# Edge attention with rows rectified on VectorE and divided on ScalarE, loads one step earlier, and a hint at every loop's back edge

## The chip, the cores and the metric

The kernel runs on one core of a Trainium2 chip. Times are device microseconds (us) of one execution. The core's engines are named as in its profile: PE (TensorE's matmuls) with PEld (its weight loads), DVE (VectorE), ACT (ScalarE), POOL (GpSimd, which here issues the indirect DMAs) and SP (SyncE, which issues the plain DMAs). Each engine works through its own list of instructions in order, and they wait for one another by semaphores.

## The reference, cut to what matters

A graph of 100000 nodes with 128 features and 50000 edges, sorted by `dst`, goes through a two-layer attention network (`_L0_gnn_ref`) and then through an edge attention with a feed-forward block (`_L1_gnn_ref`). The change rewrites the edge attention of the second part; its input is itself a rectified normalisation, so that each gathered row is normalised twice.

```python
h = jnp.maximum(_layernorm(x, axis=-1), 0.0)          # rectified normalisation
x = x + _L1_gnn_ref(h, edge_index, ...)
# inside _L1_gnn_ref, with its own x = h:
h = _layernorm(x, ln1_g, ln1_b)                       # second normalisation
Q, K, V = (h @ WQ.T, h @ WK.T, h @ WV.T)
s_concat = ...                                        # differences of the last 4 columns of x
xi = jax.nn.relu(Q[dst] + K[src] + s_concat @ WS.T)
logits = xi @ w_a
exp_s = jnp.exp(logits - max_per[dst])                # max over the edges of one dst
alpha = exp_s / (denom[dst] + 1e-09)
v_mix = V[src] + xi @ WE.T
z = jnp.zeros_like(x).at[dst].add(alpha[:, None] * v_mix)
z = z * (1.0 + gate)                                  # gate = sigmoid(deg * w_g + b_g)
```

## The kernel before

Six stages run one after the other: a first pass over all nodes in 196 groups of 512 rows, two graph layers over the edges (`gat_first`, `gat_second`), the edge attention (`edge_attention`), the feed-forward pass (`ffn_pass`, 196 groups) and the output (`squeeze_and_out`). The three stages over edges take 98 steps each; a step is 4 edges (`B`) on each of 128 partitions, so 512 edges, and each partition walks along its own run of sorted edges, carrying maximum, sum and weighted rows from edge to edge.

The order of work is written out by hand. Each engine has a list of pieces with a lag, `(lag, function)`, which `run_steps` works off: in iteration n the engine does, for each piece in the order of the list, step n - lag. After a straight head the iterations run in a `Fori` loop of 8 steps a turn (4 where no unroll is given), and the rest is straight again. All engines run their own copy of such a loop and are tied only by semaphores, so an engine may be an iteration or two ahead of another where buffers allow it.

In `edge_attention` a step goes through these pieces. POOL gathers the 4 source rows into `XX` (`fetch`), SP loads the 4 destination rows (`load_old`), and DVE overwrites those that go on with the same `dst` by copies under a mask (`carry`, L1418, with the last row kept in `back_row`, L1425). DVE takes statistics of the 8 rows (`take`, L1437, `take_moments`). ACT centres and rectifies the 8 rows in place, `centre_rows` (L1370: Relu with the negative mean as bias). DVE takes statistics of the result (`centre`, L1454, to `centre_variance`), ACT makes the roots (L1362, L1364), DVE polishes them and scales the last four columns (`polish`, `scale`, L1507, `extras`), ACT scales the rows (`scale_rows`, L1377), PE turns them, ACT applies gain and bias (`affine_rows`), PE projects, ACT rectifies (`relu_xi`), makes the gate (`gate`) and the weighted rows (`weigh`, L1387). DVE does the running maximum (`args_head`, L1528, the first DVE piece of an iteration, then `top` and `args_*`), the running state (`state`, L1564), its denominator (`total`, `inverse`), the division (`divided`, L1584: 512 elements a partition times a broadcast reciprocal) and the gate (`gated`, L1591). POOL writes the rows (`write_rows`, L1270).

`XX` has 8 slots (`DEEP`), and a gather into a slot waits until PE has turned the rows of 8 steps before (`tr_done`).

Of the kernel before, what the change touches and what calls it, by code (L numbers as in the profile page):

```python
# [19 lines left out]
P = 128  # L20
# [3 lines left out]
B = 4  # L24
# [16 lines left out]
def run_steps(eng, count, stages, unroll=SLOTS):  # L41
# [1073 lines left out]
def edge_attention(nc, k):  # L1115
# [9 lines left out]
    K_CENTRE = R + 8  # L1125
    K_SCALE = 7
    K_ARGS = 4 + B
    K_MAIN = B + 4
    K_CARRY = 1 + B
    W = k.W  # L1130
    used = []
    with ExitStack() as ctx, ExitStack() as blocks:
# [9 lines left out]
        def ring(name, n=SLOTS):  # L1142
# [6 lines left out]
        back_row = sb("back_row", [EP, P])  # L1149
        XX = sb("XX", [EP, DEEP, R, P])  # L1150
# [8 lines left out]
        nmean, nmr = sb("nmean", [EP, DEEP, R]), sb("nmr", [EP, DEEP, R])  # L1159
# [13 lines left out]
        den = sb("den", [EP, 2, B])  # L1173
# [6 lines left out]
        old_in, st_out = ring("old_in", DEEP), ring("st_out", DEEP)  # L1180
        (tr_done, hT_ready, mm_done, xi_ready, v_done, lg_done, exp_done, take_steps, centre_steps, roots_ready, logs, gate_steps, scale_steps, args_steps, main_steps,
         carry_steps, init, join_out, gj_arg, gj_steps, gj_exp, passed, loads_passed, u_ready, h_ready, gate_done, gate_ready, weighed, head_clear, head_in, carry_passed) = (
            sem(n) for n in ("tr_done", "hT_ready", "mm_done", "xi_ready", "v_done", "lg_done", "exp_done", "take_steps", "centre_steps", "roots_ready", "logs", "gate_steps",
                             "scale_steps", "args_steps", "main_steps", "carry_steps", "init", "join_out", "gj_arg", "gj_steps", "gj_exp", "passed",
                             "loads_passed", "u_ready", "h_ready", "gate_done", "gate_ready", "weighed", "head_clear", "head_in", "carry_passed"))
# [32 lines left out]
        def _(sp):  # L1218
# [31 lines left out]
            run_steps(sp, NB, [(0, load_index), (3, load_old), (3, load_inner), (10, load_offset), (13, load_out), (15, store_state)], DEEP)  # L1250

        @block.gpsimd
        def _(pool):
# [3 lines left out]
            def fetch(st):  # L1257
                s = st.slot
                pool.wait_ge(idx_in[s], 16 * (st.k + 1))
                need(pool, tr_done, st.m - 7)  # L1260
                stand_alone(pool, passed)
                for t in range(B):
                    gather(pool, XX[:, st.wslot, t], k.x1_t, IB[:, s, t:t + 1], last_row).then_inc(gat[s], 16)
# [19 lines left out]
        def _(pe):  # L1283
            def turn(st):
                pe.wait_ge(h_ready, st.m + 1)
                need(pe, hT_ready, st.m)
                for i, to in enumerate((pS, pD)):
                    for t in range(B):
                        nc.tensor.transpose(to[:, t * EP:(t + 1) * EP], XX[:, st.wslot, i * B + t], k.ident[0:EP, 0:EP])
# [32 lines left out]
            run_steps(pe, NB, [(9, logits), (7, turn), (8, project), (9, values)], DEEP)  # L1322
# [3 lines left out]
        def _(act):  # L1326
# [21 lines left out]
            def gate(st):  # L1348
                act.wait_ge(gate_done, st.m + 1)
                need(act, main_steps, (st.m - 7) * K_MAIN)  # L1350
# [15 lines left out]
            def centre_rows(st):  # L1366

                act.wait_ge(take_steps, (st.m + 1) * K_TAKE)
                for i in range(R):
                    last = act.activation(XX[:, st.wslot, i], XX[:, st.wslot, i], ACT.Relu, bias=nmean[:, st.wslot, i:i + 1])  # L1370
                last.then_inc(u_ready, 1)

            def scale_rows(st):

                act.wait_ge(scale_steps, (st.m + 1) * K_SCALE)
                for i in range(R):
                    last = act.activation(XX[:, st.wslot, i], XX[:, st.wslot, i], ACT.Identity, bias=nmr[:, st.wslot, i:i + 1],  # L1377
# [12 lines left out]
            run_steps(act, NB, [(4, roots), (2, centre_rows), (6, scale_rows), (7, affine_rows), (10, exps), (8, relu_xi), (8, gate), (10, weigh)], DEEP)  # L1390
# [9 lines left out]
        def _(v):  # L1400
            v.memset(ST[:, DEEP - 1], 0.0).then_inc(init, 1)
            v.memset(ex6[:, :, :, :], 1.0).then_inc(init, 1)
            v.memset(back_row[:, :], 0.0).then_inc(init, 1)
# [4 lines left out]
            def carry(t):  # L1408

                def one(st):  # L1410
                    s = st.slot
                    if t == 0:
                        v.wait_ge(old_in[st.wslot], 16 * (st.wk + 1))
                        v.wait_ge(inner_in[s], 16 * (st.k + 1))
# [3 lines left out]
                    c.put(v.copy_predicated(XX[:, st.wslot, B + t], KB[:, s, t:t + 1].to_broadcast([EP, P]),  # L1418
                                            XX[:, st.wslot, B + t - 1] if t else back_row[:, :]))
                return one  # L1420

            def carry_over(st):
                c = ck.at(st.m * K_CARRY, B)
                c.sync()
                c.put(v.tensor_tensor(back_row[:, :], XX[:, st.wslot, R - 1], XX[:, st.wslot, R - 1], ALU.max))  # L1425
                assert c.n == K_CARRY

            def take(i):

                def one(st):  # L1430
# [6 lines left out]
                    c.put(v.bn_stats(bn[:, i], XX[:, st.wslot, i]))  # L1437
                return one

            def take_moments(st):  # L1440
                c = ct.at(st.m * K_TAKE, R)
                c.sync()
                moments(v, c, bn, nmean[:, st.wslot], V[:, st.wslot, 0], tmpm, sign=-1.0)
                assert c.n == K_TAKE

            def centre(i):

                def one(st):
                    c = cc.at(st.m * K_CENTRE, i + 1 if i else 0)
                    if i == 0:  # L1450
                        v.wait_ge(u_ready, st.m + 1)
                        need(v, centre_steps, st.m * K_CENTRE)
                        c.put(v.tensor_scalar(eps2[:, :], V[:, st.wslot, 0], EPS, None, ALU.mult))
                    c.put(v.bn_stats(bnu[:, i], XX[:, st.wslot, i]))  # L1454
# [4 lines left out]
            def centre_sums(st):  # L1459
                c = cc.at(st.m * K_CENTRE, R + 1)  # L1460
# [5 lines left out]
            def centre_mean(st):  # L1466
                c = cc.at(st.m * K_CENTRE, R + 4)
# [4 lines left out]
            def centre_spread(st):  # L1472
                c = cc.at(st.m * K_CENTRE, R + 6)
# [3 lines left out]
            def centre_variance(st):  # L1477
                c = cc.at(st.m * K_CENTRE, R + 7)
# [4 lines left out]
            def polish(i):  # L1483

                def one(st):
                    x, y = V[:, st.wslot].rearrange("p a r -> p (a r)"), Y[:, st.wslot]
                    if i == 0:
                        v.wait_ge(roots_ready, st.m + 1)
                        need(v, tr_done, st.m - 7)
# [12 lines left out]
            def scale(st):  # L1502
                r1, rr = Y[:, st.wslot, 0:R], Y[:, st.wslot, R:2 * R]
# [3 lines left out]
                c.put(v.tensor_tensor(g4[:, st.wslot], XX[:, st.wslot, :, P - 4:P], r1.unsqueeze(2).to_broadcast([EP, R, 4]), ALU.mult))  # L1507

            def extras(st):
                c = cs.at(st.m * K_SCALE, 5)  # L1510
# [56 lines left out]
            def total(st):  # L1567
# [3 lines left out]
                c.put(v.scalar_tensor_tensor(den[:, st.slot % 2], den_in, 1e-9, den_in, ALU.add, ALU.max))  # L1571

            def inverse(st):
                dn = den[:, st.slot % 2]
# [3 lines left out]

            def divided(st):
                s = st.slot  # L1580
# [12 lines left out]

            run_steps(v, NB, [(10, args_head), (12, state(0)), (10, top(0)), (3, centre(0)), (12, state(1)), (10, top(1)), (3, centre(1)),
                              (12, state(2)), (10, top(2)), (3, centre(2)), (12, state(3)), (10, top(3)), (3, centre(3)), (12, total), (10, args_out),
# [834 lines left out]
```

## Time and profile before

| what | us |
|---|---|
| time, median of 3 runs (lowest to highest) | 6289.17 (6284.85 to 6289.87) |
| the profiled execution's own time | 6296.68 |
| its span, first to last instruction | 6294.9 |
| first pass | 62 to 799 |
| `gat_first` | 799 to 1998 |
| `gat_second` | 1998 to 3112 |
| `edge_attention` | 3112 to 4280 |
| `ffn_pass` | 4280 to 5904 |
| `squeeze_and_out` | 5904 to 6294 |

In the rows of the trace, a group of instructions stands as line, engine, operation, output<-inputs, shapes, count, then busy us, mean ns of one, and the engine's idle time just before them with what ended it. In a timeline a row begins with its start and its length in us, and a bracket gives the idle time of the engine before it. "issue" is idle time that no wait of the profile explains. Idle time of an engine that nobody waits for costs nothing.

### The profile page before, as it was taken

How to read it: one execution, taken by the hardware profiler on the slowest of the kernel's cores; microseconds unless marked ns; L12 is line 12 of the kernel's file. 1: busy time of each engine (PE TensorE's matmuls, PEld its weight loads, DVE VectorE, ACT ScalarE, POOL GpSimd, SP SyncE). 2: the span in 40 equal slices, each digit the busy share in tenths (PEclk: the TensorE clock that was granted, in tenths of full speed). 3: DMA queues.
4: the chain of work that ended last, by engine and by line, in shares of the span. 5: the costliest groups of instructions: out<-in, count | busy, mean ns of one | idle time of the engine just before them, and what ended most of it. 6: DMA issues, size and time to landing. Idle time of an engine off the chain costs nothing. (4 is left out here: it accounts for less than half of the span.)

```text
span 6294.9 us, 122405 instructions
## 1 busy us (share of the span) xinstructions
PE 5222.4 (83%) x24185; PEld 3430.6 (54%) x24185; DVE 5191.7 (82%) x22411; ACT 3432.4 (55%) x8453; POOL 3334.7 (53%) x3183
## 2 busy tenths in 40 slices
PE   4999979999996999999478888886999999999400
PEld 2555556666665888888356666663444444444200
DVE  5999957777775888888688888877999999999676
ACT  3666656666663333333199999993455544554200
POOL 1222277777772777777567777763444444444200
PEclk8999989999997888888688888898999999999755
DMA  6999966766663444444233333322222222222599
GB/s 208 357 363 359 366 187 215 214 207 208 207 210 105 144 144 142 142 143 145 78 83 89 89 89 88 88 71 88 95 95 98 97 95 95 98 97 95 218 402 392
DMA packets 781616, 1055.16 MB, mean 168 GB/s; under 512 B 230869, under 2 KB 387196, under 8 KB 781260
## 3 DMA queue, kind: packets, MB, share of 16 engines
q1 hardware_dynamic: 670956, 835.86, 39.5%
q0 software_dynamic: 82080, 164.62, 9.2%
q10 hardware_dynamic: 28224, 51.39, 2.1%
q14 instruction: 310, 2.54, 0.1%
q8 instruction: 46, 0.75, 0.1%
HBM read 494.48 MB, written 573.46 MB: 170 GB/s over the span
## 5 line engine op out<-in xcount | busy, mean ns | idle before, releaser
L1745 PE MATMUL f_pH<-f_hT,F1T 128*128 128x512 f32 x1568 | 706.4, 593 | 0.0
L1751 PE MATMUL f_pF<-f_GT,F2T 128*128 128x512 f32 x1568 | 705.4, 592 | 0.0
L1666 POOL TENSOR_TENSOR f_r<-f_vu,half 128x4 f32<-128x4 f32 x196 | 199.6, 1018 | 792.5 <-DVE f_vu L95 792.5
L507 ACT ACTIVATE g_signs<-g_pF,g_FB 128x392 f32<-128x392 f32 x784 | 454.0, 586 | 273.9 <-PE g_pF L469 269.9
L1778 ACT ACTIVATE f_GT<-f_pH,fb 128x512 f32<-128x512 f32 x784 | 538.8, 687 | 100.7 <-PE f_pH L1745 98.5
L225 POOL DMA_INDIRECT e_XX<-tab_x,e_IB x392 | 418.6, 1068 | 170.4 <-issue 130.5
L2293 POOL TENSOR_TENSOR rstd<-vpe,half 128x4 f32<-128x4 f32 x196 | 205.2, 1047 | 570.6 <-DVE vpe L95 570.6
L225 POOL DMA_INDIRECT g_XS<-tab_xx,g_IB x392 | 405.3, 1034 | 155.0 <-issue 121.9
L1270 POOL DMA_INDIRECT tab_z<-e_O,e_OB x392 | 406.8, 1038 | 149.5 <-issue 146.4
L849 POOL DMA_INDIRECT tab_x<-g_O,g_OB x392 | 405.1, 1034 | 144.7 <-issue 143.2
L225 POOL DMA_INDIRECT g_XD<-tab_xx,g_IB x392 | 411.6, 1050 | 124.0 <-issue 121.6
L1783 ACT ACTIVATE f_fT<-f_pF,c_ffn_b 128x512 f32<-128x512 f32 x196 | 134.7, 687 | 627.5 <-PE f_pF L1751 627.5
L225 POOL DMA_INDIRECT g_XS<-tab_h,g_IB x392 | 406.9, 1038 | 121.8 <-issue 119.1
L1745 PEld LDWEIGHTS f_pH<-f_hT,F1T 128*128 128x128 f32 x1568 | 283.2, 191 | 282.2 <-issue 282.2
L1751 PEld LDWEIGHTS f_pF<-f_GT,F2T 128*128 128x128 f32 x1568 | 282.7, 190 | 281.7 <-issue 281.7
L469 PE MATMUL g_pF<-row_steps,g_begun 128*128 128x393 f32 x784 | 359.6, 542 | 87.7 <-ACT g_raw L509 87.7
L938 ACT ACTIVATE g_ST<-g_MH 128x16 f32<-128x16 f32 x98 | 22.8, 233 | 705.3 <-DVE g_A L1024 705.3
L1377 ACT ACTIVATE e_XX<-e_XX,e_nmr,e_Y 128x128 f32<-128x128 f32 x784 | 310.8, 479 | 0.0
L1662 POOL TENSOR_TENSOR f_r<-f_vpe,half 128x4 f32<-128x4 f32 x196 | 204.2, 1042 | 162.5 <-DVE f_vpe L95 162.5
L1718 DVE TENSOR_SCALAR f_HN<-f_Y,f_mu,f_r 128x128 f32<-128x128 f32 x784 | 262.3, 398 | 18.9 <-issue 17.6
L1319 PE MATMUL e_pL<-c_w_a,e_xiT 128*128 128x1 f32 x784 | 121.8, 276 | 173.2 <-ACT e_xiT L1340 165.0
L1701 DVE TENSOR_SCALAR f_X<-f_X,f_mean 128x128 f32<-128x128 f32 x784 | 261.1, 392 | 1.6 <-POOL f_r L1662 1.2
(476 smaller groups left out, 16109.0 us busy)
## 6 DMA issues: line engine op xcount, KB each, us to landing
tab_xx<-X SPq DMA_DIRECT2D x196, 512.0 KB, 4.7
tab_st<-g_ST SPq DMA_DIRECT2D x196, 272.0 KB, 3.1
X<-in_x SPq DMA_DIRECT2D x196, 256.0 KB, 4.6
tab_h<-H1N SPq DMA_DIRECT2D x196, 256.0 KB, 4.5
tab_x<-X SPq DMA_DIRECT2D x196, 256.0 KB, 4.7
tab_z<-g_zero SPq DMA_DIRECT2D x98, 512.0 KB
f_X<-tab_x SPq DMA_DIRECT2D x196, 256.0 KB, 2.7
f_Z<-tab_z SPq DMA_DIRECT2D x196, 256.0 KB, 2.9
```

The costliest lines, as they stand in the source:

```text
L225: return pool.indirect_dma_start(to, None, table, bass.IndirectOffsetOnAxis(index, 0), bounds_check=last_row, oob_is_err=False)
L469: nc.tensor.matmul(pF[0:EP, 0:T + 1], begun[:, st.slot, t * EP:(t + 1) * EP], k.steps_of[:, :], start=True, stop=True).then_inc(looked, 1)
L507: act.activation(signs[:, i], pF[0:EP, 0:T], ACT.Sign, bias=FB[:, st.wslot, t, 2 + i:3 + i], scale=-1.0, accum_out=raw[:, st.slot, t, i:i ...
L849: pool.indirect_dma_start(out_t, bass.IndirectOffsetOnAxis(OB[:, st.slot, t:t + 1], 0), O[:, st.slot, t], None, bounds_check=last_row, oob ...
L1270: pool.indirect_dma_start(k.z_t[0:N, :], bass.IndirectOffsetOnAxis(OB[:, st.slot, t:t + 1], 0), O[:, st.slot, t], None, bounds_check=last_ ...
L1377: last = act.activation(XX[:, st.wslot, i], XX[:, st.wslot, i], ACT.Identity, bias=nmr[:, st.wslot, i:i + 1], scale=Y[:, st.wslot, R + i:R ...
L1701: c.put(v.tensor_scalar(X[:, s, j], X[:, s, j], mean[:, s, j:j + 1], 0.0, ALU.subtract, ALU.max))
L1718: c.put(v.tensor_scalar(HN[:, p, j], Y[:, s, j], mu[:, s, j:j + 1], r2[:, s, j:j + 1], ALU.subtract, ALU.mult))
L1745: nc.tensor.matmul(pH[c][:, :], k.F1T[:, c], hT[:, st.slot % 2], start=True, stop=True).then_inc(up_done, 1)
L1751: last = nc.tensor.matmul(pF[:, :], k.F2T[:, c], GT[:, st.slot % 2, c], start=c == 0, stop=c == 3)
L1778: act.activation(GT[:, st.slot % 2, c], pH[c][:, :], ACT.Gelu, bias=k.fb1[:, c:c + 1]).then_inc(gelu_ready, 1)
L2293: pool.tensor_tensor(rstd[:, st.slot], vpe[:, st.slot], half[:, 0:J], ALU.pow).then_inc(rstd_ready, 1)
```

## The change

Four things change, the first three in `edge_attention`.

Rows are rectified on DVE: max(x, mean) takes the place of max(x - mean, 0), in one instruction over all 8 rows (`rectify`), out of `XX` into a new buffer `U` of 8 slots. Both differ by the mean alone, which the second normalisation removes; `scale` subtracts it from the last four columns, and scales them in one more instruction (`extras_scaled`). `XX` keeps 4 slots, its gathers wait for `rectify` of 4 steps before, and `carry` reads the last row of the slot before, so that `back_row` and its copy go.

The division moves from DVE (`divided`) to ACT (`divide`, 4 instructions of 128 elements with the reciprocal as scale).

All later pieces, the loads of SP's small tables among them, have a lag that is smaller by one, since the trip to ACT for centring is gone; `gated` and `write_rows` keep theirs.

`run_steps`, which all loops use, asks for a hint at the back edge: one instruction more at the head of each loop, on every engine.

```diff
-    with eng.Fori(0, turns) as i:
+    with eng.bass.Fori(0, turns, engines=bass.OrderedEngineSet([eng.engine]), hint_back_edge=True) as i:
...
-        back_row = sb("back_row", [EP, P])
-        XX = sb("XX", [EP, DEEP, R, P])
+        XX = sb("XX", [EP, SLOTS, R, P])
+        U = sb("U", [EP, DEEP, R, P])
...
             def load_old(st):
 
-                need(sp, tr_done, st.m - 7)
+                need(sp, centre_steps, (st.m - 4) * K_CENTRE + 1)
                 stand_alone(sp, loads_passed)
-                sp.dma_start(XX[:, st.wslot, B:R], rows_from[:, steps(st), :]).then_inc(old_in[st.wslot], 16)
+                need(sp, carry_steps, (st.m - 3) * K_CARRY + 1)
+                stand_alone(sp, loads_passed)
+                sp.dma_start(XX[:, st.slot, B:R], rows_from[:, steps(st), :]).then_inc(old_in[st.slot], 16)
...
-            run_steps(sp, NB, [(0, load_index), (3, load_old), (3, load_inner), (10, load_offset), (13, load_out), (15, store_state)], DEEP)
+            run_steps(sp, NB, [(0, load_index), (2, load_old), (2, load_inner), (9, load_offset), (12, load_out), (14, store_state)], DEEP)
...
             def fetch(st):
...
-                need(pool, tr_done, st.m - 7)
+                need(pool, centre_steps, (st.m - 4) * K_CENTRE + 1)
...
             def write_rows(st):
                 pool.wait_ge(out_in[st.slot], 16 * (st.k + 1))
-                pool.wait_ge(main_steps, (st.m + 1) * K_MAIN)
+                pool.wait_ge(rows_ready, st.m + 1)
...
-            def centre_rows(st):
-
-                act.wait_ge(take_steps, (st.m + 1) * K_TAKE)
-                for i in range(R):
-                    last = act.activation(XX[:, st.wslot, i], XX[:, st.wslot, i], ACT.Relu, bias=nmean[:, st.wslot, i:i + 1])
-                last.then_inc(u_ready, 1)
...
-            run_steps(act, NB, [(4, roots), (2, centre_rows), (6, scale_rows), (7, affine_rows), (10, exps), (8, relu_xi), (8, gate), (10, weigh)], DEEP)
+            def divide(st):
+
+                s = st.slot
+                act.wait_ge(main_steps, (st.m + 1) * K_MAIN)
+                need(act, rows_out[s], 16 * B * st.k)
+                for t in range(B):
+                    last = act.activation(O[:, s, t], ST[:, st.wslot, t, 0:C], ACT.Copy, scale=den[:, s, t:t + 1])
+                last.then_inc(divided, 1)
+
+            run_steps(act, NB, [(3, roots), (5, scale_rows), (11, divide), (6, affine_rows), (9, exps), (7, relu_xi), (7, gate), (9, weigh)], DEEP)
...
-            def carry_over(st):
-                c = ck.at(st.m * K_CARRY, B)
-                c.sync()
-                c.put(v.tensor_tensor(back_row[:, :], XX[:, st.wslot, R - 1], XX[:, st.wslot, R - 1], ALU.max))
-                assert c.n == K_CARRY
...
+            def rectify(st):
+
+                v.wait_ge(take_steps, (st.m + 1) * K_TAKE)
+                need(v, tr_done, st.m - 7)
+                c = cc.at(st.m * K_CENTRE)
+                c.put(v.tensor_tensor(U[:, st.wslot], XX[:, st.slot], mean[:, st.wslot].unsqueeze(2).to_broadcast([EP, R, P]), ALU.max))
+                c.put(v.tensor_scalar(eps2[:, :], V[:, st.wslot, 0], EPS, None, ALU.mult))
...
-                c.put(v.tensor_tensor(g4[:, st.wslot], XX[:, st.wslot, :, P - 4:P], r1.unsqueeze(2).to_broadcast([EP, R, 4]), ALU.mult))
+                c.put(v.tensor_tensor(g4[:, st.wslot], U[:, st.wslot, :, P - 4:P], mean[:, st.wslot].unsqueeze(2).to_broadcast([EP, R, 4]), ALU.subtract))
+
+            def extras_scaled(st):
...
+                c.put(v.tensor_tensor(g4[:, st.wslot], g4[:, st.wslot], r1.unsqueeze(2).to_broadcast([EP, R, 4]), ALU.mult))
...
-            def divided(st):
-                s = st.slot
-                need(v, rows_out[s], 16 * B * st.k)
-                c = cm.at(st.m * K_MAIN, B + 2)
-                c.sync()
-                c.put(v.tensor_tensor(O[:, s], ST[:, st.wslot, :, 0:C], den[:, s % 2].unsqueeze(2).to_broadcast([EP, B, C]), ALU.mult))
-
             def gated(st):
                 s = st.slot
+                v.wait_ge(divided, st.m + 1)
                 v.wait_ge(gate_ready, st.m + 1)
-                c = cm.at(st.m * K_MAIN, B + 3)
-                c.sync()
-                c.put(v.scalar_tensor_tensor(O[:, s], GE[:, st.wslot], 1.0, O[:, s], ALU.add, ALU.mult))
-                assert c.n == K_MAIN, c.n
+                v.scalar_tensor_tensor(O[:, s], GE[:, st.wslot], 1.0, O[:, s], ALU.add, ALU.mult).then_inc(rows_ready, 1)
```

DVE's list puts `rectify` in second place, right behind `args_head`. This is where a turn of the loop begins on DVE, before:

```order
L60 ISA
L1523 ISA
L77 ISA x2
L77 REGISTER_ALU
L1528 TENSOR_TENSOR e_CB<-e_ST,e_start_offset 128x1
L1560 REGISTER_ALU
L77 ISA
L1564 SCALAR_TENSOR_TENSOR e_ST<-e_ST,e_Wt 128x129
```

and with the change (`rectify` is the 128x1024 row; lines are those of the changed kernel):

```order
L60 BRANCH_PREFETCH_HINT
L60 ISA
L1531 ISA
L77 ISA x2
L77 REGISTER_ALU
L1536 TENSOR_TENSOR e_CB<-e_ST,e_start_offset 128x1
L1446 ISA
L1449 TENSOR_TENSOR e_U<-e_XX,e_mean 128x1024
```

The hint stands ahead of the turn, and the long row comes between the first instruction of the running maximum and the state. On ACT a turn begins so, before:

```order
L1362 ACTIVATE e_Y<-e_V 128x16
L1364 ACTIVATE e_Y<-e_Y 128x16
L1368 ISA
L1370 ACTIVATE e_XX<-e_XX,e_nmean 128x128 x8
L1375 ISA
L1377 ACTIVATE e_XX<-e_XX,e_nmr,e_Y 128x128 x8
```

and with the change:

```order
L1364 ACTIVATE e_Y<-e_V 128x16
L1366 ACTIVATE e_Y<-e_Y 128x16
L1370 ISA
L1372 ACTIVATE e_U<-e_U,e_nmr,e_Y 128x128 x8
L1388 REGISTER_ALU
L77 ISA
L1391 ACTIVATE e_O<-e_ST,e_den 128x128 x4
```

Eight instructions ahead of the scaling have gone, and four behind it have come.

## Rows read from the trace of the kernel before

**Rows 1.** Busy time by stage: us, then each engine's busy us, clock, DMA.

```profile
core 0: us, PE busy (x) PEld busy (x) DVE busy (x) ACT busy (x) POOL busy (x), PEclk, DMA share, GB/s
1998.00:3112.00 1114.00, 1052.88 (x6098) 875.60 (x6098) 889.05 (x3162) 339.89 (x984) 820.93 (x795) 0.80 0.45 135
3112.00:4280.00 1168.00, 908.65 (x4906) 663.41 (x4906) 968.33 (x5807) 1080.99 (x2945) 828.78 (x789) 0.85 0.30 84
```

**Rows 2.** Timeline of ACT in the edge stage: start, length, instruction.

```profile
3561.88 0.23 ACT L1362 ACTIVATE e_Y<-e_V 128x16 f32<-128x16 f32 x1
...
3562.26 2.43 ACT L1370 ACTIVATE e_XX<-e_XX,e_nmean 128x128 f32<-128x128 f32 x8
3564.60 3.17 ACT L1377 ACTIVATE e_XX<-e_XX,e_nmr,e_Y 128x128 f32<-128x128 f32 x8
...
3572.95 0.23 ACT L1362 ACTIVATE e_Y<-e_V 128x16 f32<-128x16 f32 x1
```

**Rows 3.** Timeline of DVE: the first instruction of four iterations of the edge stage.

```profile
3205.58 0.15 DVE L1528 TENSOR_TENSOR e_CB<-e_ST,e_start_offset 128x1 f32<-128x1 f32 x1
...
3510.49 0.16 DVE L1528 TENSOR_TENSOR e_CB<-e_ST,e_start_offset 128x1 f32<-128x1 f32 x1 [4.10 <-issue]
...
3520.63 0.16 DVE L1528 TENSOR_TENSOR e_CB<-e_ST,e_start_offset 128x1 f32<-128x1 f32 x1 [0.19 <-issue]
...
4169.53 0.16 DVE L1528 TENSOR_TENSOR e_CB<-e_ST,e_start_offset 128x1 f32<-128x1 f32 x1
```

**Rows 4.** Waits of DVE: what, in total us, times, longest us.

```profile
DVE g_MH L536 <- issue: 43.3, 9, 5.2
...
DVE e_CB L1528 <- issue: 35.1, 36, 4.1
...
DVE g_MH L994 <- issue: 24.9, 9, 3.1
```

**Rows 5.** Timeline of PE in `gat_first`: the same matmul at four steps.

```profile
905.99 1.02 PE L443 MATMUL g_pD<-g_sdT,g_Wlr 128*128 128x512 f32 x2
...
1018.70 1.02 PE L443 MATMUL g_pD<-g_sdT,g_Wlr 128*128 128x512 f32 x2
...
1098.46 1.02 PE L443 MATMUL g_pD<-g_sdT,g_Wlr 128*128 128x512 f32 x2
...
1838.16 1.02 PE L443 MATMUL g_pD<-g_sdT,g_Wlr 128*128 128x512 f32 x2
```

**Rows 6.** Timeline of DVE around the operations that go.

```profile
3302.18 0.28 DVE L1425 TENSOR_TENSOR e_back_row<-e_XX 128x128 f32<-128x128 f32 x1
3302.38 0.16 DVE L1506 SCALAR_TENSOR_TENSOR e_nmr<-e_mu,e_Y 128x8 f32<-128x8 f32 x1
3302.46 0.18 DVE L1507 TENSOR_TENSOR e_g<-e_XX,e_Y 128x32 f32<-128x32 f32 x1
3302.57 0.28 DVE L1437 BATCH_NORM_STATS2 e_bn<-e_XX 128x6 f32<-128x128 f32 x1
...
3589.72 0.67 DVE L1584 TENSOR_TENSOR e_O<-e_ST,e_den 128x512 f32<-128x512 f32 x1
3590.31 0.30 DVE L1418 COPY_PREDICATED e_XX<-e_inner,e_back_row 128x128 f32<-128x128 int32 x1
```

**Rows 7.** Timeline of ACT in `gat_second`: four copies with a scale.

```profile
2406.68 1.29 ACT L220 ACTIVATE g_DR<-g_DR,g_FB 128x128 f32<-128x128 f32 x4
```

**Rows 8.** Timeline of POOL in the edge stage: indirect DMAs.

```profile
3586.05 1.05 POOL L225 DMA_INDIRECT e_XX<-tab_x,e_IB  x1 [0.30 <-issue]
...
3588.76 1.00 POOL L225 DMA_INDIRECT e_XX<-tab_x,e_IB  x1 [0.30 <-issue]
3590.07 1.40 POOL L225 DMA_INDIRECT e_XX<-tab_x,e_IB  x1 [0.30 <-issue]
...
3597.11 1.05 POOL L225 DMA_INDIRECT e_XX<-tab_x,e_IB  x1 [0.31 <-issue]
...
3602.39 1.04 POOL L1270 DMA_INDIRECT tab_z<-e_O,e_OB  x1 [0.30 <-issue]
```

**Rows 9.** Timeline of DVE: first statistics of the rows gathered from 3597.11 on.

```profile
3617.35 0.29 DVE L1437 BATCH_NORM_STATS2 e_bn<-e_XX 128x6 f32<-128x128 f32 x1
```

More of the change, by code:

```diff
@@ L1124, in edge_attention @@
     K_TAKE = R + 7
-    K_CENTRE = R + 8
-    K_SCALE = 7
+    K_CENTRE = R + 9
+    K_SCALE = 8
     K_ARGS = 4 + B
-    K_MAIN = B + 4
-    K_CARRY = 1 + B
+    K_MAIN = B + 2
+    K_CARRY = B
     W = k.W
@@ L1172, in edge_attention @@
         F = sb("F", [EP, HS])
-        den = sb("den", [EP, 2, B])
+        den = sb("den", [EP, SLOTS, B])
         O = sb("O", [EP, SLOTS, B, P])
@@ L1320, in logits @@
                 last.then_inc(lg_done, 1)
-            run_steps(pe, NB, [(9, logits), (7, turn), (8, project), (9, values)], DEEP)
+            run_steps(pe, NB, [(8, logits), (6, turn), (7, project), (8, values)], DEEP)
             join_pe(pe)
@@ L1376, in scale_rows @@
                 for i in range(R):
-                    last = act.activation(XX[:, st.wslot, i], XX[:, st.wslot, i], ACT.Identity, bias=nmr[:, st.wslot, i:i + 1],
+                    last = act.activation(U[:, st.wslot, i], U[:, st.wslot, i], ACT.Identity, bias=nmr[:, st.wslot, i:i + 1],
                                           scale=Y[:, st.wslot, R + i:R + i + 1])
@@ L1402, in _ @@
             v.memset(ex6[:, :, :, :], 1.0).then_inc(init, 1)
-            v.memset(back_row[:, :], 0.0).then_inc(init, 1)
+            v.memset(XX[:, SLOTS - 1, R - 1], 0.0).then_inc(init, 1)
             v.wait_ge(init, 3)
@@ L1417, in one @@
                     stand_alone(v, carry_passed)
-                    c.put(v.copy_predicated(XX[:, st.wslot, B + t], KB[:, s, t:t + 1].to_broadcast([EP, P]),
-                                            XX[:, st.wslot, B + t - 1] if t else back_row[:, :]))
-                return one
-            def carry_over(st):
-                c = ck.at(st.m * K_CARRY, B)
-                c.sync()
-                c.put(v.tensor_tensor(back_row[:, :], XX[:, st.wslot, R - 1], XX[:, st.wslot, R - 1], ALU.max))
-                assert c.n == K_CARRY
+                    c.put(v.copy_predicated(XX[:, s, B + t], KB[:, s, t:t + 1].to_broadcast([EP, P]),
+                                            XX[:, s, B + t - 1] if t else XX[:, prev, R - 1]))
+                return one
             def take(i):
@@ L1436, in one @@
                     c = ct.at(st.m * K_TAKE, i)
-                    c.put(v.bn_stats(bn[:, i], XX[:, st.wslot, i]))
+                    c.put(v.bn_stats(bn[:, i], XX[:, st.slot, i]))
                 return one
@@ L1442, in take_moments @@
                 c.sync()
-                moments(v, c, bn, nmean[:, st.wslot], V[:, st.wslot, 0], tmpm, sign=-1.0)
+                moments(v, c, bn, mean[:, st.wslot], V[:, st.wslot, 0], tmpm)
                 assert c.n == K_TAKE
+            def rectify(st):
[4 more added lines that the diff above has]
+                c.put(v.tensor_scalar(eps2[:, :], V[:, st.wslot, 0], EPS, None, ALU.mult))
             def centre(i):
                 def one(st):
[L1449 to L1454, printed above, removed]
+                    c = cc.at(st.m * K_CENTRE, i + 2)
+                    c.sync(1)
+                    c.put(v.bn_stats(bnu[:, i], U[:, st.wslot, i]))
                 return one
@@ L1570, in total @@
                 c.sync()
-                c.put(v.scalar_tensor_tensor(den[:, st.slot % 2], den_in, 1e-9, den_in, ALU.add, ALU.max))
+                c.put(v.scalar_tensor_tensor(den[:, st.slot], den_in, 1e-9, den_in, ALU.add, ALU.max))
             def inverse(st):
-                dn = den[:, st.slot % 2]
+                dn = den[:, st.slot]
                 c = cm.at(st.m * K_MAIN, B + 1)
@@ new lines, in _ @@
+            run_steps(v, NB, [(9, args_head), (2, rectify), (11, state(0)), (9, top(0)), (2, centre(0)), (11, state(1)), (9, top(1)), (2, centre(1)),
+                              (11, state(2)), (9, top(2)), (2, centre(2)), (11, state(3)), (9, top(3)), (2, centre(3)), (11, total), (9, args_out),
+                              (2, centre(4)), (11, inverse), (9, args_last), (2, centre(5)), (1, carry(0)), (2, centre(6)), (12, gated),
+                              (1, carry(1)), (2, centre(7)), (4, polish(0)), (1, carry(2)), (2, centre_sums), (4, polish(1)), (1, carry(3)),
+                              (2, centre_mean), (4, polish(2)), (1, take(0)), (2, centre_spread), (4, scale), (1, take(1)),
+                              (2, centre_variance), (1, take(2)), (4, extras_scaled), (1, take(3)), (4, extras), (1, take(4)), (1, take(5)), (1, take(6)), (1, take(7)),
```

41 lines of the change are left out of this document (19 added, 22 removed).

## The prediction, made before the changed kernel was run

> **What bounds the kernel now.** I read the busy times by stage first, then for the edge stage the timelines of its four busy engines, since a change of one stage is worth what the last wait there allows. In the edge stage ACT is busy for 1081 of 1168 us, DVE for 968, PE for 909 and POOL for 829 [rows 1]: four engines close together, so relief of one runs soon into the next. ACT is the bound. A step on it lasts 3572.95 - 3561.88 = 11.07 us, and in its timeline one instruction follows the other without a bracket of idle time [rows 2]. DVE has slack: with everything ready it needs 3520.63 - 3510.49 = 10.14 us for an iteration. Over the 86 iterations between the first and the last row of that group the stage takes 963.95 us, 11.21 each [rows 3]: more than ACT's 11.07, since once a turn of 8 iterations DVE stands still.
>
> That stall is the second thing to see. The iteration that opens a turn has 4.10 us of idle time put down to "issue", an ordinary one 0.19 [rows 3]. The same instruction, the first of the loop's body, collects 35.1 us in 36 waits in the edge stage; at 0.19 for each ordinary one, the loop's eight jumps back hold some 30 of it, 3.7 each. The first ones of the bodies in `gat_first` and `gat_second` collect 43.3 and 24.9 us, nine times each [rows 4]. No wait explains them, and they come at the jump back alone. Other engines show no such idle time at the heads of their loops.
>
> **The hint.** It adds one instruction of the sequencer to each turn on each engine, at most 196/4 = 49 turns in a loop. The 0.19 us that DVE idles at an ordinary iteration, with several such instructions in it [rows 3], bounds its price by 0.2 us a turn, on engines that mostly wait; I take none. What it gives lies between nothing and the whole stalls, 43.3 + 24.9 + about 30 us. I take the whole of a stall, because the idle time sits at the jump and nowhere else; what that is worth depends on who waits for DVE.
>
> In `gat_first` PE sets the pace, and it feels the stall in part. From 905.99 to 1018.70 it does 10 steps without a turn of DVE in them, 11.27 us each; from 1098.46 to 1838.16 it does 64 steps with eight, 11.56 us each [rows 5]. The difference, 0.29 x 8 = 2.3 us a turn, times nine turns is 21 us; ten steps are a short sample, so I take 20, with 0 and 43 as ends. In `gat_second` PE is busy for 1053 of 1114 us [rows 1], the beginning and the end included; DVE's nine stalls of 3 us lie beside PE's work, so 0, with 25 as the far end. The first pass, `ffn_pass` and the output show no stall at the jump: 0.
>
> **The edge stage, engine by engine.** DVE loses the division, which holds it from 3589.72 to 3590.31, 0.59 us, and the copy into `back_row`, 0.20 us. It gains `rectify`, 1024 elements. Between 128 elements (0.28 us) and 512 (0.67) an element costs 1.02 ns, so 1024 take 1.19 us; instructions overlap by 0.08, so it holds DVE for 1.11. One more scaling of four columns is 0.11 us (3302.46 to 3302.57) [rows 6]. The sum is 10.14 - 0.79 + 1.22 = 10.57 us. `rectify` waits for the last moments of the same engine, one instruction earlier; behind it stands the state, which needs nothing from it. No broadcast over 1024 elements is in the trace, but the division has the same operand and element cost, so I allow 1.0 to 1.4 us.
>
> ACT loses the eight centring instructions, 3564.60 - 3562.26 = 2.34 us [rows 2], and gains four copies with a scale; four such in the layer before last 1.29 us in all [rows 7], some 1.2 of it for themselves. That leaves 11.07 - 2.34 + 1.2 = 9.9 us. `divide` waits for DVE's reciprocal, and the rest of ACT's iteration (gain and bias, exponentials, `relu_xi`, weights) is queued behind it; DVE's `gated` waits for `divide`. But one iteration lies between each of these and its user, so a wait shifts ACT by part of an iteration and does not repeat. PE needs 909 us of busy time in 98 steps, 9.3 each [rows 1], and keeps behind. SP's loads go out an iteration earlier relative to the steps they serve, beside everything.
>
> POOL is next, and its busy time hides how near it is. From 3586.05 to 3597.11 it issued four gathers and four writes in 11.06 us with 0.30 us between them, nothing waiting; where nothing stretches them, four take 3602.39 - 3597.11 = 5.28 us, so eight take 10.56. The difference is stretches: the gather at 3590.07 took 1.40 us instead of 1.00 [rows 8], and it began while DVE was in its 0.67 us division of 3589.72 [rows 6]; it goes on as if it had begun when that ended. The statistics, which run for longer in all, stretch nothing. `rectify` has two operands in SBUF like the division, and lasts 1.19 us. POOL's starts are 1.32 us apart, so nine times in ten one of them falls into it and loses half of it, 0.9 x 0.6 = 0.54 us; `gated`, 0.67 us, costs half of 0.34 = 0.17. So 10.56 + 0.71 = 11.27 us a step by chance of phase, with 10.56 (no hit) and 12 (each a whole hit) as ends.
>
> The Trainium skill has a rule that speaks against this part: its page SBUF — State Buffer, section "SBUF: two separate sides", says that VectorE instructions with two SBUF inputs and GpSimd share a port pair as an exclusive lock, held for the whole instruction. The trace agrees, with 1.40 us against 1.00; by the rule alone `rectify` would stretch POOL up to its whole length.
>
> So DVE allows 86 x (11.21 - 10.57) = 55 us, less 3 for the turns' 0.3 us residue and small waits: 52; POOL alone would allow nothing. POOL has a margin first: the gathers begun at 3597.11 are used at 3617.35 [rows 8, 9], 20.2 us later, and four starts take 5.3, so at most 15 us are left to lose, some 20 steps at 0.7. For these 20 DVE decides, 20 x 0.6 = 12 us; for the other 66 something between DVE's 10.57 and POOL's 11.27, of which I take the half, 66 x 0.3 = 20 us. Sum 32, ends 0 and 52.
>
> **Sum.** 6296.7 - 20 - 32 = 6244.7 us in the profiled execution's terms. It was 7.5 us above the median of the runs shown, so 6237.
>
> **The rivals.**
>
> POOL never binds: its starts fall into step with DVE. A start that is held leaves with the end of `rectify`; the next ones follow by 1.32, and seven more fit into 10.57 us if nothing else holds them. Then the edge stage gives 52 and the time is 6217. For it speaks that a held start sets the phase anew each step; against it `gated`. Chance 0.22.
>
> The hint does nothing: the stalls stay. `gat_first` gives 0, and in the edge stage eight stalls of 3.7 us are DVE's own now, 30 of its 55; POOL takes half of the remaining 25, so 12 us, 6277. For it: no row shows such an instruction at work. Against: the stall is exactly at the jump. Chance 0.12. The Trainium skill, page Runtime: NRT & Kernel Launch, section "Instruction fetch mechanics", says that prefetch is purely sequential and that a taken branch out of the window waits for a fetch; the 4.10 us agree with the second half, and by the first half a hint could not help, which is this rival.
>
> POOL binds at once: 11.27 against 11.21 now from the first steps, the margin used up in filling the pipeline. The edge stage loses 86 x 0.06 = 5, `gat_first` gives 20, but the hint's share is uncertain: 6274 to 6285, about no change. Chance 0.12.
>
> Slower: POOL misses a start in each of DVE's steps. The eighth start after a release by `rectify` comes 1.19 + 1.3 + 6 x 1.32 = 10.4 us after the beginning of the step, 0.16 before the next `rectify`. If `gated` or the state take more than that 0.16 us from the seven, it runs into `rectify` at its beginning and is held for all of it, and POOL does seven starts a step: 8/7 x 10.57 = 12.1 us for its eight. Thirteen steps use up the margin; for the other 73 the stage pays 12.1 - 11.21 = 0.9, 65 us, less 8 before, less 20 in `gat_first`: 37 slower, 6326. Against it: once DVE waits for gathers, it moves with POOL and the phase with it. Chance 0.07.
>
> **How the numbers follow.** My forecast, 6237, has 0.47. A measurement of this kernel tells a change of about 0.2%, 12.6 us, from none. Faster by that (below 6276.6): 0.47 + 0.22, half of the third case and half of the fourth, with a little more for their lower ends: 0.80. Within it: 0.13. Slower: 0.07. The range runs from 6206 (POOL out of the way, a little more from both graph layers) to 6280, which leaves out the slower case, the upper part of the fourth and the far low end.
>
> **What would show it.** The waits of DVE after the change: the three "issue" groups of [rows 4] shrink to some tenths of a us a turn, or they stay (hint). The spacing of DVE's first instruction in the edge stage: 10.6 us, or near 11.3 with waits for gathers in front of the statistics (POOL). POOL's indirect DMAs: some of 1.5 to 2.2 us, begun within `rectify`. ACT: idle time in front of `divide`, as it is no longer the bound. PE in `gat_first`: 64 steps in some 720 us. It is wrong if `rectify` costs far more than 1.2 us, if DVE waits for ACT's `divide` in every step, or if the jump's stall has another cause than what the hint acts on.

## The result, and the profile of the changed kernel

The changed kernel takes 6278.55 us (median; 6272.98 to 6282.80), the kernel before, timed beside it, 6294.74 us (6282.81 to 6300.62). The ratio is 0.9975, 95% interval 0.9968 to 0.9981: 16 us faster, a little more than the 0.2% that a measurement can tell. The forecast was 52 us. Direction and range held; the size did not.

The busy times by stage, of the changed kernel, come first (columns as in [rows 1]; the stretches are `gat_first`, `gat_second` and the edge stage).

```profile
core 0: us, PE busy (x) PEld busy (x) DVE busy (x) ACT busy (x) POOL busy (x), PEclk, DMA share, GB/s
799.00:1981.00 1182.00, 1034.73 (x5304) 743.64 (x5304) 878.53 (x2970) 727.00 (x2549) 824.15 (x793) 0.93 0.65 200
1981.00:3096.00 1115.00, 1056.12 (x6098) 878.07 (x6098) 892.04 (x3162) 339.45 (x984) 832.35 (x795) 0.80 0.45 135
3096.00:4258.00 1162.00, 902.02 (x4906) 652.05 (x4906) 1011.52 (x5807) 977.81 (x2553) 868.15 (x788) 0.86 0.30 84
```

`gat_first` went from 1198.6 to 1181.4 us, `gat_second` from 1113.5 to 1114.6, the edge stage from 1166.5 to 1160.8, each from its first to its last instruction. Against [rows 1] ACT lost 103 us of busy time in the edge stage, DVE gained 43, POOL gained 39 with as many instructions (788 for 789). `ffn_pass` and the output came out 2 us longer each. So the first graph layer gave 17 us and the edge stage 6. These are lengths in one trace of each kernel, and a stage can differ by some us without a change: the kernel before and the run without the hint below have the same `gat_first`, in 1198.6 and 1194.5 us.

The waits of DVE, in answer to [rows 4] (total us, times, longest us):

```profile
DVE e_bn L1435 <- DMA e_XX<-tab_x,e_IB: 46.5, 40, 3.4
...
DVE e_CB L1536 <- issue: 12.7, 32, 1.0
...
DVE g_MH L536 <- issue: 10.0, 4, 3.0
...
DVE g_MH L994 <- issue: 3.6, 9, 0.4
```

The three groups at the heads of the loops fell from 43.3, 24.9 and 35.1 us to 10.0, 3.6 and 12.7. On top stands a new one: the statistics of the gathered rows wait for the gathers, 40 times.

PE in `gat_first`, the last two of the four steps of [rows 5]:

```profile
1095.87 1.02 PE L443 MATMUL g_pD<-g_sdT,g_Wlr 128*128 128x512 f32 x2
...
1816.77 1.02 PE L443 MATMUL g_pD<-g_sdT,g_Wlr 128*128 128x512 f32 x2
```

These are the two ends of the 64 steps with turns in them: 720.90 us, 11.26 each. Before it was 11.56, and 11.27 without a turn. All that PE felt of the stall is gone.

DVE in the edge stage, the same iterations that [rows 3] begins and ends with, and three between:

```profile
3189.18 0.16 DVE L1536 TENSOR_TENSOR e_CB<-e_ST,e_start_offset 128x1 f32<-128x1 f32 x1
...
3375.92 0.16 DVE L1536 TENSOR_TENSOR e_CB<-e_ST,e_start_offset 128x1 f32<-128x1 f32 x1
...
3466.64 0.21 DVE L1536 TENSOR_TENSOR e_CB<-e_ST,e_start_offset 128x1 f32<-128x1 f32 x1
...
4006.28 0.16 DVE L1536 TENSOR_TENSOR e_CB<-e_ST,e_start_offset 128x1 f32<-128x1 f32 x1
...
4145.03 0.16 DVE L1536 TENSOR_TENSOR e_CB<-e_ST,e_start_offset 128x1 f32<-128x1 f32 x1
```

The first 18 iterations took 186.74 us, 10.37 each; the other 68 took 769.11, 11.31 each. All 86 took 955.85 against 963.95 before. From 3466.64 on lie 48 iterations, six whole turns, that serve as the measure for the experiments: 539.64 us, 11.24 each (11.25 in the same 48 of the kernel before).

The groups of POOL in these 48 iterations (busy us and mean ns, then idle time before them):

```profile
L225 POOL DMA_INDIRECT e_XX<-tab_x,e_IB x192 | 226.1, 1178 | 58.6 <-issue 58.6
L1272 POOL DMA_INDIRECT tab_z<-e_O,e_OB x193 | 197.5, 1023 | 58.8 <-issue 51.2 <-DVE e_bnu L1457 3.4 <-DVE e_mu L1472 2.4
```

Each of the 385 DMAs has 0.30 us before it and nothing more, so POOL waits for nobody: 226.1 + 197.5 + 58.6 + 58.8 = 541.0 us, the whole stretch. In the same iterations of the kernel before POOL waited 20.4 us for PE's transposes, and its gathers took 1067 ns. Where the extra time comes from is seen in the timelines of DVE

```profile
3701.20 0.16 DVE L1536 TENSOR_TENSOR e_CB<-e_ST,e_start_offset 128x1 f32<-128x1 f32 x1 [0.18 <-issue]
...
3711.75 0.16 DVE L1536 TENSOR_TENSOR e_CB<-e_ST,e_start_offset 128x1 f32<-128x1 f32 x1
3711.94 1.23 DVE L1449 TENSOR_TENSOR e_U<-e_XX,e_mean 128x1024 f32<-128x1024 f32 x1
...
3719.96 0.29 DVE L1435 BATCH_NORM_STATS2 e_bn<-e_XX 128x6 f32<-128x128 f32 x1 [1.21 <-DMA e_XX<-tab_x,e_IB]
...
3723.33 0.16 DVE L1536 TENSOR_TENSOR e_CB<-e_ST,e_start_offset 128x1 f32<-128x1 f32 x1
```

and of POOL at the same place:

```profile
3710.76 0.99 POOL L1272 DMA_INDIRECT tab_z<-e_O,e_OB  x1 [0.30 <-issue]
3712.05 2.02 POOL L225 DMA_INDIRECT e_XX<-tab_x,e_IB  x1 [0.30 <-issue]
3714.39 1.16 POOL L225 DMA_INDIRECT e_XX<-tab_x,e_IB  x1 [0.31 <-issue]
3715.85 0.99 POOL L225 DMA_INDIRECT e_XX<-tab_x,e_IB  x1 [0.30 <-issue]
```

`rectify` runs from 3711.94 to 3713.17. The gather begun at 3712.05 ends about 1 us late, 0.90 us after the end of `rectify`, almost as if it had begun there. In these 48 iterations 42 gathers begin within `rectify`: those begun 0.12 us into it took 2.02 us, at 0.39 1.75, at 0.68 1.43, behind 1.13 1.01. The five begun within its first 0.03 us were not held (1.01 to 1.04), nor were the 30 DMAs that were already under way, and `rectify` itself lasts 1.22 to 1.23 us in all 48. DVE's iteration is 10.55 us where nothing is late (3711.75 - 3701.20); the next is 11.58, with 1.21 us of waiting for gathers in it. ACT, which set the pace before, starts an iteration 9.90 us after the last one where it does not wait:

```profile
3716.34 0.23 ACT L1364 ACTIVATE e_Y<-e_V 128x16 f32<-128x16 f32 x1
...
3726.24 0.23 ACT L1364 ACTIVATE e_Y<-e_V 128x16 f32<-128x16 f32 x1
```

### The profile page after: what moved, and what is told of

The parts are those of the page before. It is cut to its first block and busy times, and to the rows that moved or that the text cites. A ratio compares the mean times of both kernels' runs of the same rounds, so it can differ in the third digit from the quotient of the medians.

```text
span 6277.7 us, 123090 instructions
## 1 busy us (share of the span) xinstructions
PE 5205.2 (83%) x24185; PEld 3416.5 (54%) x24185; DVE 5237.1 (83%) x22411; ACT 3325.3 (53%) x8061; POOL 3386.9 (54%) x3183
## 3 DMA queue, kind: packets, MB, share of 16 engines
q14 instruction: 247, 2.02, 0.1%
## 5 line engine op out<-in xcount | busy, mean ns | idle before, releaser
L225 POOL DMA_INDIRECT e_XX<-tab_x,e_IB x392 | 456.5, 1164 | 132.9 <-issue 127.8
L1372 ACT ACTIVATE e_U<-e_U,e_nmr,e_Y 128x128 f32<-128x128 f32 x784 | 310.9, 479 | 0.6 <-DVE e_ex L1521 0.4
```

Of the source, the lines that this page charges most:

```text
L225: return pool.indirect_dma_start(to, None, table, bass.IndirectOffsetOnAxis(index, 0), bounds_check=last_row, oob_is_err=False)
L1372: last = act.activation(U[:, st.wslot, i], U[:, st.wslot, i], ACT.Identity, bias=nmr[:, st.wslot, i:i + 1], scale=Y[:, st.wslot, R + i:R + ...
```

## The experiments

Theory P: in the edge stage POOL sets the pace, since DVE's instructions with two operands in SBUF, `rectify` above all, stretch its DMAs. Rival D: the new waits between DVE, ACT and the gathers set it, and POOL's stretches only fill idle time. The measure is the spacing of DVE's first instruction over the same 48 iterations, beside the time of the whole kernel.

**The hint alone.** The kernel before with one line of the change:

```
-    with eng.Fori(0, turns) as i:
+    with eng.bass.Fori(0, turns, engines=bass.OrderedEngineSet([eng.engine]), hint_back_edge=True) as i:
```

> The kernel before with the hinted back edge alone; the edge stage's work stays as it was. Theory A (the hint removes VectorE's stall at the jump; what the stage gains is what waited for VectorE): gat_first 1198 to 1181 us, gat_second unchanged at 1113, edge stage from 1166.5 to about 1155, since ScalarE's own 11.07 us per step takes the place of 11.21; total about 28 us below the kernel before, 6267, and so some 12 below the changed kernel. That would say that the rebuilt edge stage gave nothing, or cost some us. Rival (the gain in the edge stage came from the moved work, not from the hint): gat_first 1181 and the edge stage stays at 1166, total about 17 below the kernel before.

6274.40 us, ratio to the kernel before 0.9972 (0.9961 to 0.9983). `gat_first` took 1181.3 us, `gat_second` 1112.5, the edge stage 1155.5. DVE's starts are 11.07 us apart, ACT's own iteration of [rows 2]:

```profile
3476.99 0.16 DVE L1528 TENSOR_TENSOR e_CB<-e_ST,e_start_offset 128x1 f32<-128x1 f32 x1
...
4008.32 0.16 DVE L1528 TENSOR_TENSOR e_CB<-e_ST,e_start_offset 128x1 f32<-128x1 f32 x1
```

The stages came out as theory A expected, the total gain as 19 us, not 28; in the trace, 24 us shorter, `ffn_pass` took 1628.9 us for 1624.1 and gave back 5. The hint by itself gives all that the whole change gives (the two intervals overlap), and in the trace the rebuilt edge stage is 5 us longer than the old one with the hint.

**The rebuilt edge stage without the hint.** The changed kernel with the old loop line back.

> The changed kernel with the old loop, without the hint. Theory P (GpSimd sets the edge stage's pace at 11.3 us per step): VectorE needs 10.55 us, so it has some 0.75 x 8 = 6 us to spare in a turn and a stall of about 3 us fits into it; edge stage 1161 us as with the hint, gat_first back to 1198, total about 6295. Rival D (VectorE's own chain with its new waits sets the pace): each of eight jumps in the edge stage costs its stall again, 8 x 2.7 = 22 us, edge stage 1182, total about 6317.

6298.46 us, ratio 1.0011 (1.0002 to 1.0020). `gat_first` 1194.5, edge stage 1171.1: between the two expectations, 10 us above P's. The waits of DVE and of POOL in 48 iterations (552.14 us, 11.50 each):

```profile
DVE e_CB L1536 <- issue: 37.3, 19, 6.0
DVE e_bn L1435 <- DMA e_XX<-tab_x,e_IB: 15.1, 12, 1.6
```

```profile
L225 POOL DMA_INDIRECT e_XX<-tab_x,e_IB x192 | 226.2, 1178 | 58.6 <-issue 58.6
L1272 POOL DMA_INDIRECT tab_z<-e_O,e_OB x193 | 209.8, 1087 | 58.8 <-issue 55.2 <-DVE e_bnu L1457 2.7 <-DVE e_mu L1472 0.9
```

POOL waited for nobody here either. The stretch is 12.5 us longer than with the hint, and 12.3 of that are the writes, 209.8 against 197.5 us busy. So POOL's pace itself depends on what DVE does meanwhile. The timelines show where the writes lost it: 12 of them begin within `rectify` and take 8.3 us more than 1.0 each, with the hint none does. That it is the stall which moves them there is likely, but was not tried by itself. For the change as a whole the run says that without the hint it would have been no gain at all.

**One bank for the values (control), and the means in PSUM.** If the stretch comes from two SBUF operands, one of them in PSUM must end it. The stage's eight PSUM buffers are all in use, so the values' two were made one:

```
                 p = st.slot % 2
-                need(pe, weighed, st.m - 1)
+                need(pe, weighed, st.m)
...
-                    nc.tensor.matmul(pV[p][0:EP, t * P:(t + 1) * P], ...
+                    nc.tensor.matmul(pV[0][0:EP, t * P:(t + 1) * P], ...
```

> The changed kernel with one PSUM bank for the values in place of two, which frees a bank; it is the control for the run with the means in that bank. TensorE's values of a step now wait for ScalarE's weights of the step before. Both theories: TensorE has some 2 us to spare in a step, so the edge stage stays within 5 us of 1161 and the total within 5 us of the changed kernel; if the wait does not fit, the stage is longer and this run says by how much.

The other run has this too, and

```
-        mean, nmr = sb("mean", [EP, DEEP, R]), sb("nmr", [EP, DEEP, R])
+        nmr = sb("nmr", [EP, DEEP, R])
+        mean = pV[1][0:EP, 0:DEEP * R].rearrange("p (d r) -> p d r", d=DEEP)
```

> As the control with one bank for the values, and the means of rectify in the bank that it frees: rectify then has one operand in SBUF and one in PSUM, and everything else is the same. Theory P (GpSimd's indirect DMAs are stretched by the VectorE instruction with two SBUF operands and set the pace): the DMAs begun during rectify take about 1.05 us in place of 1.75, GpSimd needs 10.56 + 0.17 = 10.7 us per step, the edge stage falls from 1161 to some 1115 and the total to some 45 us below the control. Rival D (the gathers' and the division's new waits set the pace, GpSimd's stretches only fill its idle time): the edge stage stays within 5 us of the control's. Rival S (the stretch comes from any long VectorE instruction, wherever its operands lie): the DMAs begun during rectify still take 1.75 us and nothing moves.

The control missed: 6543.99 us, ratio 1.0402 (1.0388 to 1.0416), and the run with the means in PSUM is its equal, 6543.87 us, 1.0401 (1.0387 to 1.0415). In the control TensorE waits for the weights in each step, 233.4 us in the 1000 from 3300 on, the granted clock over the stage falls from 0.86 to 0.73, and an edge step takes 13.65 us (655.33 us in the 48 iterations):

```profile
L1313 PE MATMUL e_pV<-WVT,e_hT 128*128 128x128 f32 x590 | 197.1, 438 | 233.4 <-ACT e_Wt L1382 233.4
```

At that pace POOL waits for DVE 218.9 us, so the pair says nothing on the pace. It does say something on the stretch, against rival S: the gathers take 1090 ns in the control and 1016 with the means in PSUM (both in 3110 to 4400; the control's two groups come first):

```profile
L225 POOL DMA_INDIRECT e_XX<-tab_x,e_IB x387 | 421.9, 1090 | 131.0 <-issue 128.9 <-DVE e_bnu L1457 1.8 <-DVE e_tmpu L1467 0.3
L1272 POOL DMA_INDIRECT tab_z<-e_O,e_OB x352 | 353.4, 1004 | 381.6 <-DVE e_O L1592 218.9 <-issue 158.7 <-DVE e_tmpu L1478 3.0
```

```profile
L225 POOL DMA_INDIRECT e_XX<-tab_x,e_IB x386 | 392.4, 1016 | 133.7 <-issue 131.8 <-DVE e_bnu L1458 0.9 <-DVE e_tmpu L1467 0.6
```

At this pace the two runs move in step, so the same gather can be compared. In the control it begins 0.12 us into `rectify`, which starts at 3730.82; with the means in PSUM 0.11 us into it, at 3730.95 (control first):

```profile
3730.94 1.97 POOL L225 DMA_INDIRECT e_XX<-tab_x,e_IB  x1 [0.31 <-issue]
```

```profile
3731.06 1.00 POOL L225 DMA_INDIRECT e_XX<-tab_x,e_IB  x1 [0.30 <-issue]
```

In the 48 iterations 48 gathers begin within `rectify` in each run. In the control they take 13.7 us more than 1.0 each, with the means in PSUM none takes over 1.01. `rectify` lasts 1.22 to 1.23 us in both, so rival S falls.

**The same pair, mended.** TensorE issues the values one iteration later, when the bank is free:

```
-            run_steps(pe, NB, [(8, logits), (6, turn), (7, project), (8, values)], DEEP)
+            run_steps(pe, NB, [(8, logits), (6, turn), (7, project), (9, values)], DEEP)
```

> Control again, mended: one PSUM bank for the values as before, but TensorE issues the values of a step one iteration later (lag 9 in place of 8), so that ScalarE's weights have freed the bank by then. Both theories: edge stage within 5 us of the changed kernel's 1161, total within 5 us of it.

> The mended control with the means of rectify in the bank that is free, so that rectify has one operand in SBUF and one in PSUM. The run with the first control has shown that the DMAs begun during rectify then take 1.0 us. Theory P (GpSimd's stretches set the pace): eight DMAs take 10.56 us and gated's 0.17, so VectorE's 10.55 and GpSimd's 10.7 us decide; in the some 72 steps that went at 11.3 us the edge stage gains 0.55 us each, 1161 to about 1120, the total to about 40 us below the changed kernel, 6238. Rival D (the waits of VectorE's and ScalarE's new chain set the pace): edge stage within 5 us of 1161.

The control took 6290.00 us, ratio 0.9994 (0.9984 to 1.0003), with 11.26 us an iteration. Its edge stage is 6 us longer than the changed kernel's (1166.7), a little over the 5 allowed; the iterations cost the same, so the rest lies in the filling and emptying of the pipeline. In total it lies 11 us above the changed kernel, twice what was allowed. With the means in PSUM and nothing else changed (two small DVE instructions, of 0.17 us each, touch them as well): 6243.39 us, ratio 0.9916 (0.9903 to 0.9930), edge stage 1122 us, and 10.55 us an iteration:

```profile
3462.26 0.16 DVE L1537 TENSOR_TENSOR e_CB<-e_ST,e_start_offset 128x1 f32<-128x1 f32 x1
...
3968.75 0.16 DVE L1537 TENSOR_TENSOR e_CB<-e_ST,e_start_offset 128x1 f32<-128x1 f32 x1
```

One DVE and one POOL row of this run show the cause gone: `rectify` lasts as long as before, and the DMA begun in it takes 0.98 us.

```profile
3705.29 1.22 DVE L1450 TENSOR_TENSOR e_U<-e_XX,e_pV 128x1024 f32<-128x1024 f32 x1
```

```profile
3705.74 0.98 POOL L1273 DMA_INDIRECT tab_z<-e_O,e_OB  x1 [0.30 <-issue]
3707.02 1.05 POOL L225 DMA_INDIRECT e_XX<-tab_x,e_IB  x1 [0.30 <-issue]
...
3720.40 1.61 POOL L225 DMA_INDIRECT e_XX<-tab_x,e_IB  x1 [0.30 <-issue]
```

The 1.61 us at 3720.40 belong to `gated`, which runs from 3720.27 to 3720.94 and has two SBUF operands still. DVE's waits for gathers, 28.5 us in 26 times in the same iterations of the changed kernel, are gone. Theory P holds in size (about 1120 and 6238 expected), rival D falls: its waits are all still there. This version beats both kernels. POOL is still without a pause here: its 380 DMAs in this stretch and the idle time before them take 507.6 us, 10.69 for eight. That is more than DVE's 10.55, and POOL's lead pays for the difference to the end of the stage.

**One write less.** POOL's load is cut instead of its stretches:

```
-                for t in range(B):
+                for t in range(B - 1):
                     pool.indirect_dma_start(k.z_t[0:N, :], ...
```

(and the counts that wait for these writes, 16 * (B - 1)).

> The changed kernel with three of the four write DMAs of an edge step, so a quarter of z's rows is not written; VectorE and ScalarE do all their work. Theory P: GpSimd has seven DMAs of 1.32 us and stretches of 0.7, 9.95 us a step, less than VectorE's 10.55, so VectorE decides; edge stage 1161 to some 1108, total about 50 us below the changed kernel. Rival D: the chain between the engines is as it was, edge stage within 5 us of 1161.

6231.29 us, ratio 0.9899 (0.9884 to 0.9914), edge stage 1113 us, 10.67 us an iteration. The waits changed sides, in POOL's groups in the 48 iterations:

```profile
L225 POOL DMA_INDIRECT e_XX<-tab_x,e_IB x192 | 216.2, 1126 | 58.6 <-issue 58.6
L1272 POOL DMA_INDIRECT tab_z<-e_O,e_OB x143 | 146.3, 1023 | 91.3 <-DVE e_O L1592 54.1 <-issue 32.7 <-DVE e_V L1483 3.3
```

POOL now waits for DVE's `gated`, DVE no longer for gathers. With DVE's and ACT's work untouched, this too speaks against D. The transfers of these writes are gone as well, so by itself this run would not tell POOL's time from theirs.

**`rectify` in two halves.** The second half stands right ahead of the fifth statistics instruction, and SP's loads wait for it (DVE's list, cut):

```
-(2, rectify), ...                    (2, centre(4)),
+(2, rectify(0)), ... (2, rectify(1)), (2, centre(4)),
```

> The changed kernel with rectify in two halves of 512 elements, the second right ahead of the fifth statistics instruction. Theory P with stretches by chance of phase: each half lasts 0.67 us and costs GpSimd half of 0.34 us like gated, 0.34 for both in place of 0.54, so its step falls from 11.3 to 11.1 us and the edge stage by some 15 us to 1146. Rival D: VectorE has one instruction and 0.1 us more in a step, edge stage 1161 or some us longer.

6257.79 us, ratio 0.9940 (0.9924 to 0.9955), edge stage 1140 us, 10.90 us an iteration: a larger gain than the 1146 and 11.1 expected. POOL's DMAs take 1069 and 1067 ns. In this stretch it began 382 of them, for 524.5 us with the idle time before them, so eight cost 10.98:

```profile
L225 POOL DMA_INDIRECT e_XX<-tab_x,e_IB x191 | 204.1, 1069 | 58.3 <-issue 52.5 <-DVE e_V L1488 5.5 <-DVE e_O L1597 0.3
L1272 POOL DMA_INDIRECT tab_z<-e_O,e_OB x191 | 203.9, 1067 | 58.2 <-issue 50.3 <-DVE e_O L1597 5.2 <-DVE e_V L1488 2.7
```

DVE waits for no gather in these iterations: 10.90 is its own pace there, and POOL's lead pays the little that is missing. The same work in two instructions stretches POOL less than in one (10.98 against 11.27 for eight), which fits with a DMA that loses what is left of the instruction it meets.

## Why the prediction missed, step by step

**The miss.** 52 us were forecast, and the traces differ by 17 (6294.9 and 6277.7). Of the 35 that are missing the edge stage holds 26 (32 forecast, 6 measured). `gat_first` holds 3; the others, put at 0, came out longer by 1 to 2 us each.

**The hint** was right where it was counted. In `gat_first` 20 us were forecast, 17 came, and the run with the hint alone has the same 17. DVE's waits at the head of that loop went from 43.3 to 10.0 us. In `gat_second` they went from 24.9 to 3.6, and as forecast the stage gained nothing from it. The Trainium skill's page Runtime: NRT & Kernel Launch, section "Instruction fetch mechanics", says that prefetch is purely sequential; by that a hint at a jump backwards would change nothing. These waits do not agree, and they decide. The hint's price was put at none. `ffn_pass`, which gains nothing from it, took 1623 and 1624 us in the two traces without the hint and 1625 to 1629 in the eight with it, so some us are possible; no run shows them by themselves.

**The engines' new loads** were right one by one. DVE 10.57 us forecast, 10.55 measured; `rectify` 1.19, measured 1.23; ACT 9.9, measured 9.90, with `divide` at 1.26 us; its new idle time stands not in front of `divide` (0.3 us in the 48 iterations), where the prediction looked for it, but in front of instructions that read PE's results (34.4, 14.9 and 7.6 us). POOL 11.27, measured 541.0/48 = 11.27 in these 48 iterations; it is no constant, as the next paragraph and the run without the hint show.

**The first 20 steps** came out: 18 went at DVE's pace and saved 18 x (11.09 - 10.37) = 13 us against the kernel before (12 forecast). The number of steps is in part luck. The gathers begun at 3201.86 are used at 3226.94, 25.1 us later; 15 steps on, those begun at 3376.29 are used at 3384.11, 7.8 us later, and DVE waits for them. So POOL lost 17.3 us at 1.15 a step, going at 11.63, where the prediction had 15 us at 0.7.

**The step that failed** is the term for the other 66 steps, "something between DVE's 10.57 and POOL's 11.27, of which I take the half", 20 us gained. There is no half-way. These 68 iterations went at 11.31 us, POOL's whole load, against (963.95 - 18 x 11.09)/68 = 11.24 before: 5 us lost. Together with the 13 this is the 8 us by which the 86 iterations became shorter. The prediction's own figures, with POOL's 11.27 as the pace, give the same: 12 - 66 x (11.27 - 11.21) = 8; so its lower end of 0 was near, and the error is the half alone. Once POOL's lead was used up, DVE could go no faster than the gathers came; POOL had no idle time to make it good from. The prediction had worked out both ends, and halved between them as if the engines took turns. Once the lead is gone, the slowest engine's load, with its stretches, is the pace.

**The rivals.** "POOL binds at once" had the time (6274 to 6285, against 6278.55) and the pace, but not at once: the lead carried 18 steps. "POOL never binds" fell: the phase does not settle where DMAs escape `rectify`; it is what the stage becomes when `rectify` stretches nothing (10.55 us, means in PSUM). "The hint does nothing" fell by the first experiment; that its 6277 lies as near is chance, since both of its terms were wrong. The slower case, a missed start in each step at 12.1 us, was not seen: no six turns of any run with eight DMAs and the values in two banks went slower than 11.50.

A gather begun at the head of `rectify` took 1.97 us with both operands in SBUF and 1.00 us with one of them in PSUM. The Trainium skill's page SBUF — State Buffer, section "SBUF: two separate sides", says that a VectorE instruction with two SBUF inputs and a GpSimd operation that reads SBUF exclude each other from a shared port pair, and that the one which starts first keeps it for its whole instruction. The runs agree where `rectify` comes first, with and without the second operand. Where the DMA came first, `rectify` was not held: it starts 0.19 us or less after DVE's instruction ahead of it, with a DMA under way, and lasts its 1.22 to 1.23 us.

## What to carry to other kernels

Before work is moved to an engine, add up every engine's load per step, with the stretches that the moved work causes on others, and take the largest as the pace: slack in a queue buys a number of steps, not a rate. A long VectorE instruction with two SBUF operands was paid for by GpSimd's indirect DMAs; with the small operand in PSUM, or with shorter instructions, the same work cost them nothing, or less. And a gain that comes as a bundle is worth taking apart: here one line in the loop gave all of it, and the rest paid only after its side effect was removed (6243 us, against 6274 with the hint alone).

## What was not expected

- The stall at the jump differs from loop to loop: up to 4.1 us in the edge stage before, up to 6.0 in the rebuilt one without the hint, 1.0 with it. In `gat_first` up to 3.0 us were left with the hint, in `gat_second` 0.4; why they differ stays open.
- Taking one of two PSUM banks from the values cost 265 us, not 5: TensorE waited 3.2 us in every step, and the granted clock of the stage went from 0.86 to 0.73. One iteration more between the two users brought nearly all of it back.
- The same DVE work went at about 10.2 us an iteration before the loop and at 10.55 in it.
